# Attention and BitLinear feed-forward in one kernel: projections by token chunk, and the norms moved behind the gate/up products

**Profile.** One profiled execution on the slowest core, in us unless ns is written; L12 is line 12 of the kernel. 1 busy time (PEld: TensorE's weight loads), 2 busy tenths in 40 slices (PEclk: granted clock), 3 DMA queues, 4 the chain that ended last, 5 costly groups with the idle time before them and its releaser, 6 DMA issues.

```text
span 3913.8 us, 61968 instructions; the slowest of 8 cores (3893.4 to 3913.8 us)
## 1 busy us (share of the span) xinstructions
PE 3685.2 (94%) x22528; PEld 1563.2 (40%) x22528; DVE 1940.0 (50%) x2980; ACT 1497.8 (38%) x1802; POOL 549.5 (14%) x340
## 2 busy tenths in 40 slices
PE   7999999999789999999995799999999999999998
PEld 2444333344333444434432244444444444444443
DVE  3445556545646645575454434444444444444444
ACT  3345445554435555454443222222222222222222
POOL 0111144221214411353111000000000000000000
PEclk9999999999899999999997899999999999999999
DMA  4245355443425543453124222122221222212221
GB/s 117 50 99 128 71 124 130 121 126 71 129 59 138 145 124 88 115 143 83 34 74 141 76 44 49 46 54 60 60 58 40 52 60 60 60 42 52 56 49 46
DMA packets 451850, 320.26 MB, mean 82 GB/s; under 512 B 365920, under 2 KB 395104, under 8 KB 450656
## 3 DMA queue, kind: packets, MB, share of 16 engines
q1 hardware_dynamic: 451552, 316.30, 32.2%
HBM read 210.57 MB, written 46.93 MB: 66 GB/s over the span
## 4 chain that ended last, share of the span: by engine, by line
PE 75%; DVE 8%; issue 6%; DMA 4%; ACT 3%; SPq 2%; POOL 2%; DVEq 0%; ACTq 0%; POOLq 0%
PE bank L448 22%; PE bank L553 11%; PE bank L518 9%; PE bank L490 9%; PE sbank L469 8%; PE sbank L537 7%; PE sbank L538 6%; PE bank L499 2%; DMA wf_sc<-pq 2%; DVE h L947 2%; PE bank L501 1%; POOL pq L999 1%; ACT sg L713 1%; DVE st L833 1%; ACT L713 1%
## 5 line engine op out<-in xcount | busy, mean ns | idle before, releaser
L758 DVE TENSOR_TENSOR plo<-pf 128x1024 bf16<-128x1024 f32 (+3 forms) x640 | 737.0, 1192 | 555.0 <-ACT pf L622 548.6
L622 ACT ACTIVATE pf<-sbank,negC 128x1024 f32<-128x1024 f32 (+3 forms) x640 | 595.7, 982 | 680.9 <-DVE sbank L750 345.4
L537 PE MATMUL sbank<-wg,xqt 128*128 128x512 fp8e4 x2048 | 777.2, 380 | 69.2 <-DVE h L947 69.2
L538 PE MATMUL sbank<-wu,xqt 128*128 128x512 fp8e4 x2048 | 777.3, 380 | 0.0
L713 ACT ACTIVATE sg<-sbank,cg 128x512 f32<-128x512 f32 x256 | 175.7, 687 | 1054.2 <-PE sbank L538 1053.9
L947 DVE TENSOR_TENSOR h<-sbank,sg 128x512 f32<-128x512 f32 x256 | 176.5, 690 | 762.6 <-ACT sg L713 761.7
L553 PE MATMUL bank<-wd,hqt 128*128 128x512 fp8e4 x2048 | 447.2, 379 | 1.1 <-DVE zb L858 1.1
L537 PEld LDWEIGHTS sbank<-wg,xqt 128*128 128x128 bf16 x2048 | 200.3, 98 | 332.2 <-issue 98.2
L553 PEld LDWEIGHTS bank<-wd,hqt 128*128 128x128 bf16 x2048 | 200.3, 98 | 243.0 <-issue 1.6
L538 PEld LDWEIGHTS sbank<-wu,xqt 128*128 128x128 bf16 x2048 | 200.4, 98 | 235.5 <-issue 1.4
L469 PE MATMUL sbank<-qh,kh 64*128 64x512 bf16 (+3 forms) x1280 | 229.1, 354 | 52.4 <-ACT pf L622 50.3
(11 more groups left out here) (111 smaller groups left out, 5141.6 us busy)
## 6 DMA issues: line engine op xcount, KB each, us to landing
pw<-wf SPq DMA_DIRECT2D x192, 512.0 KB, 4.7
wst<-wp SPq DMA_DIRECT2D x45, 512.0 KB, 5.4
xst<-xt SPq DMA_DIRECT2D x16, 1024.0 KB, 7.5
rb<-ri_sc SPq DMA_DIRECT2D x128, 128.0 KB, 3.6
zb<-x SPq DMA_DIRECT2D x32, 512.0 KB, 4.7
y<-zb SPq DMA_DIRECT2D x32, 512.0 KB, 2.6
wf_sc<-pq SPq DMA_DIRECT2D x96, 128.0 KB, 4.1
oth_sc<-onh SPq DMA_DIRECT2D x64, 128.0 KB, 3.1
```

The costliest lines, as they stand in the source:

```text
L537: e.matmul(bank[bg], xqt[b % 4][:, dh * 128:dh * 128 + 128], wg[:, ws], start=dh == 0, stop=dh == 7)
L538: i = e.matmul(bank[bg + 1], xqt[b % 4][:, dh * 128:dh * 128 + 128], wu[:, ws], start=dh == 0, stop=dh == 7)
L622: e.activation(two(pf[ip], a), two(s_bank[i], a), AF.Exp, bias=negC, scale=0.125).then_inc(C["ex"], C.up("ex", (g, i)))
L758: e.tensor_tensor(two(plo[ip], a), two(pf[ip], a), hv, ALU.subtract).then_inc(C["lo"], C.up("lo", (g, i)))
```

**Old kernel.**

| what | value |
|---|---|
| median of the runs | 3914.01 us (lowest 3909.83) |
| profiled execution, its own time | 3915.38 us |
| its span on the slowest core | 3913.8 us (cores 3893.4 to 3913.8) |
| TensorE busy | 3685.2 us, 94% |
| VectorE busy | 1940.0 us, 50% |
| ScalarE busy | 1497.8 us, 38% |
| GpSimd busy | 549.5 us, 14% |
| DMA | 320.26 MB, mean 82 GB/s |
| mean granted TensorE clock of the core | 0.982 |

**Task.**

```python
def attn(x, Wq, Wk, Wv, Wr):            # x: 16 x 2048 x 1024, 16 heads of 64
    q, k, v = ((x @ W).reshape(b, s, 16, 64) for W in (Wq, Wk, Wv))
    scores = einsum('bqhd,bkhd->bhqk', q, k) / 8 - 50.0 * triu(ones(s, s), k=1)
    out = einsum('bhqk,bkhd->bqhd', softmax(scores), v).reshape(b, s, 1024)
    return out @ Wr
def weight_quant(w):                     # values -1, 0, 1 times the mean of |w|
    scale = 1.0 / clip(mean(abs(w)), 1e-05)
    return clip(round(w * scale), -1.0, 1.0) / scale
def act_quant(x):                        # 8 bits, scaled by the row's maximum
    scale = 127.0 / clip(max(abs(x), axis=-1), 1e-05)
    return clip(round(x * scale), -128.0, 127.0) / scale
def ffn(x, w_gate, w_up, w_down):        # inner size 4096
    lin = lambda x, w: einsum('bsi,oi->bso', act_quant(x), weight_quant(w))
    return lin(silu(lin(x, w_gate)) * lin(x, w_up), w_down)
x = layernorm(x + attn(x, Wq, Wk, Wv, Wr))
x = layernorm(x + ffn(x, w_gate, w_up, w_down))
```

**Change tried.**

- The projections of pair m run by token chunk (v, k and q of chunk 0, then of chunk 1, ...) and are spread over 20 groups that begin 11 groups before the pair and end in its ninth group. Values wait only for their own chunk of v. Weights are loaded one group ahead of their split instead of two, and later.
- x has an array for each chunk, and the second sequence's chunk is loaded as soon as pair 7 has projected its own.
- The preparation runs without a break through pairs 1 to 14, in place in a ring of five tiles, with four tiles of result. Wr is split in its last steps, stored in DRAM and read back at the start of the last pair; wg and wu are both loaded at its tenth group, and the output projections start two groups earlier, two in three groups.
- At the very start, the v weight is loaded and its high part made before x.
- In the blocks, residual, norms and quantisation stand behind the eight gate/up tiles on VectorE and ScalarE, and the second norm comes one block earlier. In the two loops of ScalarE and VectorE below only the new order is shown; the removed lines are in the listing above.

```diff
 def plan_projections():
-    fill = {}
-
-    def add(more):
-        for g, hs in more.items():
-            fill.setdefault(g, []).extend(hs)
-    for c, g in ((1, 0), (2, 3), (3, 6)):
-        add({g + i: [((0, w, c), 0), ((0, w, c), 1)] for i, w in enumerate("vkq")} if c > 1 else
-            {0: [((0, "v", 1), 0), ((0, "v", 1), 1)],
-             1: [((0, w, 1), hf) for w in "kq" for hf in (0, 1)]})
-    for n in range(NP - 1):
-        m = n + 1
-        if m == 8:
-            add(spread([(m, w, c) for c in range(4) for w in "vkq"], NG * n + 3, NG * n + 19))
-        else:
-            first = {0: 10, 8: 1}.get(n, 0)
-            add(spread([(m, w, c) for w in "vkq" for c in range(4)], NG * n + first, NG * n + 19))
+
+    fill = {0: [((0, "v", 1), 0), ((0, "v", 1), 1)],
+            1: [((0, w, 1), hf) for w in "kq" for hf in (0, 1)]}
+    for c, g in ((2, 3), (3, 6)):
+        for i, w in enumerate("vkq"):
+            fill[g + i] = [((0, w, c), 0), ((0, w, c), 1)]
+    for m in range(1, NP):
+        fill.update(spread([(m, w, c) for c in range(4) for w in "vkq"], NG * m - 11, NG * m + 8))
     return fill
...
 def plan_weights():
     at = {(0, w): -1 for w in "vkq"}
-    at.update({(1, "v"): 8, (1, "k"): 9, (1, "q"): 10, (2, "v"): 15, (2, "k"): 18, (2, "q"): 21})
-    for m in range(3, NP):
-        if m == 8:
-            at.update({(m, w): NG * 7 + i for i, w in enumerate("vkq")})
-        elif m == 9:
-            at.update({(m, w): NG * 8 + i for i, w in enumerate("vkq")})
-        else:
-            at.update({(m, "v"): NG * (m - 2) + 9, (m, "k"): NG * (m - 2) + 15, (m, "q"): NG * (m - 1) + 1})
+    at.update({(1, w): 7 + i for i, w in enumerate("vkq")})
+    for m in range(2, NP):
+        at.update({(m, w): NG * (m - 1) + 5 + 2 * i for i, w in enumerate("vkq")})
     return at
...
-X_IN.update({NG * 7 + 1 + 2 * c + hf: [(1, c, hf)] for c in range(4) for hf in (0, 1)})
-
-PREP_SLOTS = [g for n in list(range(1, 7)) + list(range(8, 15)) for g in range(NG * n, NG * n + NG)]
+X_IN.update({NG * 7 - 4 + 5 * c + hf: [(1, c, hf)] for c in range(4) for hf in (0, 1)})
+
+PREP_SLOTS = list(range(NG, NG * 15))
 PREP = [("gap", 0, 20), ("gap", 0, 21)]
 for _m in range(3):
     PREP += [("abs", _m, i) for i in range(32)] + [("gap", _m, i) for i in range(9)]
-    PREP += [("q", _m, i) for i in range(32)] + [("gap", _m, i + 9) for i in range(1)]
+    PREP += [("q", _m, i) for i in range(32)] + [("gap", _m, i + 9) for i in range(3)]
+for _i in range(8):
+    PREP += [("r", 0, _i), ("gap", 3, 2 * _i), ("gap", 3, 2 * _i + 1)]
 PREP_NO = {g: k for k, g in enumerate(PREP_SLOTS)}
+
+
+def ring_user(k):
+
+    return next((PREP[j] for j in range(k - 5, -1, -5) if PREP[j][0] != "gap"), None)
 
 
 def prep_step(k, *kinds):
     return PREP[k] if 0 <= k < len(PREP) and PREP[k][0] in kinds else None
 
 
-WR0 = NG * 15 + 11
-WR_AT = {WR0 + 2 * b + jt: (b, jt) for b in range(4) for jt in (0, 1)}
+WR0 = NG * 15 + 9
+WR_AT = {WR0 + 3 * b + jt: (b, jt) for b in range(4) for jt in (0, 1)}
...
+    wrh_sc = dram("wrh_sc", [128, DC * D], BF16, "Internal")
+    wrl_sc = dram("wrl_sc", [128, DC * D], BF16, "Internal")
...
-        xh = pa("xh", [128, DC * S], BF16)
-        xl = pa("xl", [128, DC * S], BF16)
+        xh, xl = [], []
+        for c in range(4):
+            xh.append(pa(f"xh{c}", [128, DC * 512], BF16))
+            xl.append(pa(f"xl{c}", [128, DC * 512], BF16))
...
-        pw = [pa(f"pw{i}", [128, 1024], F32) for i in range(3)]
-        pu = [pa(f"pu{i}", [128, 1024], F32) for i in range(2)]
-        pq = [pa(f"pq{i}", [128, 1024], FP8) for i in range(2)]
-        vth = [pa(f"vth{i}", [128, 512], BF16) for i in (0, 1)]
-        vtl = [pa(f"vtl{i}", [128, 512], BF16) for i in (0, 1)]
+        pw = [pa(f"pw{i}", [128, 1024], F32) for i in range(5)]
+        pq = pa("pq", [128, 4 * 1024], FP8)
...
-            if prep_step(k + 2, "abs", "q"):
+            if prep_step(k + 2, "abs", "q", "r"):
                 kind, m, i = PREP[k + 2]
-                if k >= 3:
-                    e.wait_ge(C["pa"], C.at("pa", [t for t in PREP[:k] if t[0] != "gap"][-1]))
-                e.dma_start(out=pw[(k + 2) % 3], in_=wf_in[m, :, i * 1024:(i + 1) * 1024]).then_inc(
-                    C[f"pw{(k + 2) % 3}"], C.up(f"pw{(k + 2) % 3}", (kind, m, i), 16))
+                prev = ring_user(k + 2)
+                if prev and prev[0] == "abs":
+                    e.wait_ge(C["pa"], C.at("pa", prev))
+                if prev and prev[0] == "q":
+                    e.wait_ge(C["pp"], C.at("pp", prev[1:]))
+                if prev and prev[0] == "r":
+                    e.wait_ge(C["pr"], C.at("pr", prev[2]))
+                src = wr_in if kind == "r" else wf_in[m]
+                e.dma_start(out=pw[(k + 2) % 5], in_=src[:, i * 1024:(i + 1) * 1024]).then_inc(
+                    C[f"pw{(k + 2) % 5}"], C.up(f"pw{(k + 2) % 5}", (kind, m, i), 16))
+            if prep_step(k - 2, "r"):
+                i = PREP[k - 2][2]
+                e.wait_ge(C["pr"], C.at("pr", i))
+                e.dma_start(out=wrh_sc[:, i * 1024:(i + 1) * 1024], in_=rhl[:, 0:1024]).then_inc(
+                    C["rs"], C.up("rs", (i, 0), 16))
+                e.dma_start(out=wrl_sc[:, i * 1024:(i + 1) * 1024], in_=rhl[:, 1024:2048]).then_inc(
+                    C["rs"], C.up("rs", (i, 1), 16))
...
+            if g + 1 in W_IN and g >= 0:
+                for m, w in W_IN[g + 1]:
                     load_w(m, w, staged)
                     staged = (m, w)
...
             if g == NG * 15:
-                e.wait_ge(C["pl"], C.at("pl", (15, "q", 3)))
+                e.wait_ge(C["pj"], C.at("pj", (15, "q", 1)))
+                e.wait_ge(C["rs"], C.at("rs", (7, 1)))
+                e.dma_start(out=wrh, in_=wrh_sc).then_inc(C["wrhl"], C.up("wrhl", 0, 16))
+                e.dma_start(out=wrl, in_=wrl_sc).then_inc(C["wrhl"], C.up("wrhl", 1, 16))
+            if g == NG * 15 + 2:
                 e.wait_ge(C["av"], C.at("av", NG * 15 - 1))
-                for p in (0, 1):
-                    e.wait_ge(C[f"ps{p}"], C.at(f"ps{p}", (2, 31 - p)))
-                    e.wait_ge(C[f"vt{p}"], C.at(f"vt{p}", (15, 2 + p)))
-                for i in range(4):
-                    e.dma_start(out=wrs[:, i * 2048:(i + 1) * 2048], in_=wr_in[:, i * 2048:(i + 1) * 2048]).then_inc(
-                        C[f"wr{i}"], C.up(f"wr{i}", 0, 16))
-            if g == NG * 15 + 2:
-                load_res(0)
+                for p in range(4):
+                    e.wait_ge(C[f"ps{p}"], C.at(f"ps{p}", (2, 28 + p)))
+                for b in range(3):
+                    load_res(b)
                 load_ob(0)
                 load_ob(1)
+            if g == NG * 15 + 9:
+                e.wait_ge(C["pj"], C.at("pj", (15, "q", 3)))
                 e.dma_start(out=wg, in_=wf_sc[0]).then_inc(C["wgl"], C.up("wgl", 0, 16))
-                load_res(1)
-                load_res(2)
-            if g == NG * 15 + 8:
-                e.wait_ge(C["wrl"], C.at("wrl", 3))
                 e.dma_start(out=wu, in_=wf_sc[1]).then_inc(C["wul"], C.up("wul", 0, 16))
                 load_res(3)
                 load_res(4)
-            if g > WR0 and (g - WR0) % 2 == 0 and (g - WR0) // 2 <= 4:
-                load_ob((g - WR0) // 2 + 1)
+            if g > WR0 and (g - WR0) % 3 == 0 and (g - WR0) // 3 <= 4:
+                load_ob((g - WR0) // 3 + 1)
             if g == G_ALL:
                 e.wait_ge(C["av"], C.at("av", G_ALL - 1))
                 e.dma_start(out=wd, in_=wf_sc[2]).then_inc(C["wdl"], C.up("wdl", 0, 16))
...
-        for b in range(NB + 2):
-            if b >= 2:
-                store_y(b - 2)
-            if 4 <= b + 1 < NB:
-                transpose_x(b + 1)
+            if (g - WR0 - 7) % 3 == 0 and 0 <= (g - WR0 - 7) // 3 < 4:
+                transpose_x((g - WR0 - 7) // 3)
+        for b in range(NB + 1):
             if b == 0:
                 for p in (0, 1):
                     e.wait_ge(C[f"so{p}"], C.at(f"so{p}", (15, 2 + p)))
-            if b < NB:
-                for half in (0, 1):
-                    e.wait_ge(C["hq"], C.at("hq", (b, 2 * half + 1)))
+            for half in (0, 1):
+                if b < NB:
                     if b >= 2 and half == 0:
                         e.wait_ge(C["dn"], C.at("dn", (b - 2, 1)))
+                    e.wait_ge(C["hq"], C.at("hq", (b, 2 * half + 1)))
                     e.dma_start_transpose(
                         hqt[b % 2][:, half * 2048:(half + 1) * 2048].rearrange("p (blk t) -> p blk t", blk=16),
                         hq[:, half * 2048:(half + 1) * 2048]).then_inc(
                         C[f"ht{half}"], C.up(f"ht{half}", b, 16))
+                if half == 0 and EARLY <= b + 1 < NB:
+                    transpose_x(b + 1)
             if 6 <= b + 3 < NB:
                 load_ob(b + 3)
             if 5 <= b + 3 < NB:
                 load_res(b + 3)
+            if b:
+                store_y(b - 1)
...
```

(162 more changed lines are left out.)

60 lines of the change are left out of this document (10 added, 50 removed).

**After the run.** New time over old: 0.9516, so faster.

The changed kernel takes 3721.2 us in its fastest run against 3909.0 us for the kernel before; the ratio is 0.9516, with a 95% interval of 0.9488 to 0.9544, so the change saves about 189 us (0.0484 times 3912 us). In several executions of either kernel one die ran at a lower granted clock than the other (the median of all runs of the changed kernel is 4100.0 us for that reason), and every ratio here leaves those executions out.

The account below looks back on a forecast made before the run. TensorE was taken to bound the kernel, so only its idle time and lowered clock could be won. 3914 - 45 (blocks) - 50 (entry) - 50 (middle) - 5 (start) = 3764 us, 8 times in 10 between 3715 and 3825 us.

Parts of the forecast that it names:

- The blocks: Gate/up and down token blocks: norms moved behind the gate/up products fit beside down and output projections, ending TensorE's waits; 45 us.
- The entry: Passage from the last pair into the blocks: Wr split long before and projections filling the last pair's first nine groups; 50 us.
- The two 4 MB loads together: Entry into the blocks: two 4 MB weight loads starting together ahead of small loads keep part of the entry's gain away.
- The middle of attention: Second sequence's x reload and the quantisation's short rings, mid-attention: chunks and five buffers should free 50 us.
- The start: Start of the kernel: the 21 us wait for the first split weight shrinks by perhaps 5 us.
- The way to slower: SyncE's in-order queue holds back transposes and weights 10 us in each of 16 pairs: about 3925 us; over 2% slower 0.02.

**Why the prediction was right, and where it was not.**

I forecast 3764 us (3715 to 3825), a gain of 150 us in four terms. It came to 3721 us, a gain of about 189 us: inside the range, but with one cause wrong and two terms too small. That the total came out inside owes something to luck and to a wide range: of the entry's two named causes one gave 12 us and the other at most 8, and over 50 us came from two that I had not named. No single edit is the main cause. The gain is TensorE's idle and half-clock time given back in several places: the token blocks (52 us), the entry into them (some 70 us in four parts), the rings of the weight quantisation (34 us, with a wide interval) and, by the trace only, the reload of x (about 20 us) and the start (about 6 us). TensorE's waits for VectorE's gate times up product, which were 69.2 us, are 9.1 us.

- **The blocks.** Forecast: norms between the gate/up tiles make TensorE wait, and behind the tiles they fit beside the other products; 45 us. Right in mechanism and nearly in size. With the old order put back in the blocks alone the kernel lost 52 us and the wait came back with 58.5 us in 59 pieces. I had said that some 12 us of VectorE's work would move, 16 with their waits; some 10 us moved, all of VectorE's work behind the tiles takes 17.3 us with its waits, and 10.3 us of room are left before the next product.
- **The entry.** Forecast: 50 us, for the hole of 21.7 us by the load and split of Wr, and for projections that fill the last pair. The size was too small and this step failed in its cause. With all projections put ahead of their pair the time did not change (ratio 0.9516 both times); the last pair's groups without filling cost some 8 us, which the slowest core does not show, so the filling gave at most that. With Wr loaded and split late as well, the kernel lost 12 us. The largest part is one that I read over in the diff and gave no term: two output projections in three groups instead of two, begun two groups earlier. Undone in the changed kernel it cost 39 us, made alone in the old kernel it saved 41 us, and the wait of the next projection for VectorE's residual went from 23.9 to 2.5 us. The gain is larger than the wait: TensorE ran at half clock for a time behind each wait, and the stage of the blocks became 12 us shorter too. The old hole of 21.7 us was for about half the 4 MB load of wg, issued just ahead of 8 KB of row sums for which VectorE, and behind it ScalarE and TensorE, had to wait 19.1 us. With wg's load moved in the old kernel (and that of wu by one group) the hole was 11.4 us, and the kernel took 18 us less by the ratio, 12 us by its last pair over the eight cores. The rest of the hole was not taken apart: the 4 MB of Wr and the blocks' loads stood ahead in the same queue. 39, 12, 12 to 18 and at most 8 us make 63 to 77 us, if they add up, since they were measured in different kernels.
- **The two 4 MB loads together.** The changed kernel starts the loads of wg and wu together, and I took something off for that. It costs hardly anything: the two stand behind the small load of their group, and VectorE waited 4.0 us for row sums in the last pair.
- **The middle of attention.** Forecast: 50 us for the short rings and the reload of x. With the short rings put back alone, 34 us by the fastest runs and 43 us by the ratios are lost, with a wide interval; the 43 us include a first pair that ran some 25 us long on two cores, at a clock of 0.81, for another reason. ScalarE stood 134.2 us in front of its step behind GpSimd. Pairs 7 and 8, where x is exchanged, fell from 298.2 to 268.0 us; 6.3 us of that came back in pair 6, and some 4 us are the rings', which leaves 20 us. That x by chunk gave these was argued from the traces and not tried alone. Even now pair 7 takes 144.2 us at a clock of 0.94 on the slowest core, and 134.1 us at 0.99 on core 0. Pairs 6 and 7 together take 258 us on core 0 and 271 us on the slowest core, whose span is 19 us longer; why they differ from core to core stays open.
- **The start.** Forecast: 5 us. The first matmul comes at 14.4 instead of 21.0 us, and the end of pair 0's second quarter 5.9 us earlier. Read from the trace, not tried.
- **The way to slower.** The fear was that SyncE's queue, waiting in order in nearly every group with weights loaded one group ahead, would hold back 10 us in each pair. The full pairs without events take some 123.7 us in both kernels, and in one of them (pair 14 of the changed kernel) TensorE is busy 122.3 of 124 us at full clock: that is its own pace.

The terms as measured, 52 for the blocks, 63 to 77 for the entry, 34 to 43 for the rings, 20 for x and 6 for the start, give 175 to 198 us, beside 189 us.

**What to carry to other kernels.**

Before a hole is put down to the big transfer beside it, ask which instruction the in-order engine stood in front of, and for what: here a load of 8 KB behind 4 MB in one queue stopped VectorE, and through it ScalarE and TensorE. Work that frees a bank for TensorE's next product must not stand behind a whole norm in its engine's queue; one group more of distance was worth about 40 us, more than the longer rings and not far from the reordering of the blocks. Work that is off the path belongs beside the stage in which its engine is idle anyway.

**What the runs showed of the hardware.**

- A wait of TensorE costs more than its own length: after the 8.60 us wait its 512-column matmuls started 0.43 us apart instead of 0.215 for another 3.7 us. In the kernel before, with these waits, the granted clock was 0.83 in 2140 to 2170 us and 0.89 in 2170 to 2215 us; with the output projections at three groups' distance and nothing else changed it was 1.00 in the last 60 us of the pair. The Trainium skill, page "TensorE: Matmul & The Clock Gate", section "The HAM clock gate (the "warmup" mystery)", has half rate as the clock's state after idleness, and this trace agrees (0.43 us apart behind 8.60 us of idleness).
- The issue of a DMA can itself take long: 9.21 us for one obl load of 256 KB behind 4 MB of Wr and the first blocks' loads, 6.12 us at the same place in the kernel before, where the median is 0.68 us.
- An 8 KB load issued 2.5 us behind a 4 MB load in one queue landed 17.1 us after its issue; the median of such loads is 3.0 us. With the 4 MB load moved away, VectorE's wait for it fell from 19.1 to 8.7 us.
